# Two-layer attention, table-coded feed-forward and token-selecting block on one core: loads, zeroing and VectorE units moved

**Profile.** One profiled execution on the slowest core, in us unless ns is written; L12 is line 12 of the kernel. 1 busy time (PEld: TensorE's weight loads), 2 busy tenths in 40 slices (PEclk: granted clock), 3 DMA queues, 4 the chain that ended last, 5 costly groups with the idle time before them and its releaser, 6 DMA issues.

```text
span 926.2 us, 13521 instructions
## 1 busy us (share of the span) xinstructions
PE 866.7 (94%) x5384; PEld 723.9 (78%) x5384; DVE 687.6 (74%) x849; ACT 356.2 (38%) x676; POOL 12.9 (1%) x15
## 2 busy tenths in 40 slices
PE   7899999999889899999999999999995999896997
PEld 6798999989777688877878888888784445785996
DVE  5889898999769888898998883444453676776664
ACT  6475766756442212122121212222222012774552
POOL 1100000000000000000000000000000000000000
PEclk9899999999899999999999999999998899997999
DMA  7101111213243101010010101006435424621000
GB/s 265 40 25 64 54 34 41 64 41 100 100 158 126 34 0 35 1 34 17 17 35 10 43 0 58 1 0 261 171 125 209 163 117 161 247 92 45 1 0 23
DMA packets 25553, 69.78 MB, mean 75 GB/s; under 512 B 2976, under 2 KB 11552, under 8 KB 23328
## 3 DMA queue, kind: packets, MB, share of 16 engines
q1 hardware_dynamic: 25024, 67.52, 20.1%
q0 software_dynamic: 480, 1.57, 0.6%
HBM read 55.98 MB, written 13.11 MB: 75 GB/s over the span
## 4 chain that ended last, share of the span: by engine, by line
PE 73%; DVE 16%; issue 3%; ACT 3%; DMA 3%; POOL 0%; SPq 0%; DVEq 0%; ACTq 0%
PE PS L798 22%; PE PS L849 10%; PE PS L983 6%; PE PS L1085 5%; PE PS L642 4%; PE PS L704 4%; PE PS L927 4%; PE PS L1097 2%; PE PS L1026 2%; DVE spare L1452 2%; PE PS L657 1%; PE PS L718 1%; PE PS L727 1%; PE PS L744 1%; PE PS L755 1%
## 5 line engine op out<-in xcount | busy, mean ns | idle before, releaser
L798 PE MATMUL PS<-ys,wtabA 128*128 (+1 forms) x576 | 141.2, 402 | 12.9 <-DVE hf L1675 9.9
L798 PEld LDWEIGHTS PS<-ys,wtabA 128*128 128x128 f32 x576 | 111.8, 195 | 38.2 <-issue 13.0
L1260 ACT ACTIVATE sg<-PS 128x512 f32<-128x512 f32 x42 | 25.1, 599 | 193.0 <-PE PS L798 193.0
L798 PE MATMUL PS<-ys,wtabB 128*128 (+1 forms) x384 | 89.7, 389 | 0.0
L642 PE MATMUL PS<-xs,w_sb 128*128 128x256 f32 x672 | 84.9, 289 | 3.5 <-issue 3.5
L642 PEld LDWEIGHTS PS<-xs,w_sb 128*128 128x128 f32 x672 | 83.4, 197 | 4.8 <-issue 4.8
L798 PEld LDWEIGHTS PS<-ys,wtabB 128*128 128x128 f32 x384 | 72.1, 188 | 15.0
L1675 DVE TENSOR_TENSOR hf<-sg,PS 128x512 f32<-128x512 f32 x42 | 29.0, 690 | 51.9 <-ACT sg L1260 22.1
L849 PE MATMUL PS<-hs,wtabA 128*128 128x512 f32 x272 | 66.6, 389 | 0.0
L849 PEld LDWEIGHTS PS<-hs,wtabA 128*128 128x128 f32 x272 | 51.0, 188 | 10.8 <-issue 0.3
L1452 DVE TENSOR_SCALAR spare<-bit,lut_diff,lut_sb 128x1536 int32<-128x1536 int32 x55 | 58.8, 1087 | 0.0
(11 more groups left out here) (223 smaller groups left out, 1477.3 us busy)
## 6 DMA issues: line engine op xcount, KB each, us to landing
idx_raw<-in_idx SPq DMA_DIRECT2D x22, 384.0 KB, 3.3
y_dram<-yc SPq DMA_DIRECT2D x8, 512.0 KB, 3.6
y_raw<-y_dram SPq DMA_DIRECT2D x4, 1024.0 KB, 7.7
x<-in_xT SPq DMA_DIRECT2D x2, 2048.0 KB, 10.5
wq_sb<-in_wq SPq DMA_DIRECT2D x2, 2048.0 KB, 7.3
h_dram<-h_tile SPq DMA_DIRECT2D x16, 256.0 KB, 2.0
out_rows<-out_tile SPq DMA_DIRECT2D x16, 256.0 KB, 2.0
wo_sb<-in_wo SPq DMA_DIRECT2D x1, 4096.0 KB, 13.3
```

The source lines that it names most:

```text
L798: mm = nc.tensor.matmul(PS[:, 4 + 2 * (f % 2) + q, :], w[a][:, q * D + k * P:q * D + (k + 1) * P], ys[b][:, k, bass.ds(c * CF, CF)], start ...
```

**Old kernel.**

| what | before |
|---|---|
| TensorE matmul busy | 866.7 us (94%) |
| VectorE busy | 687.6 us (74%) |
| ScalarE busy | 356.2 us (38%) |
| GpSimd busy | 12.9 us |
| TensorE waiting for VectorE's hf | 13.3 us in 5 waits, longest 5.4 |
| TensorE waiting for VectorE's first ys | 3.0 us |
| granted clock, 30 to 60 us | 0.89 |
| granted clock, 700 to 720 us | 0.74 |
| last out_rows store, wq load, bias loads issued at | 709.78, 710.33, 712.04 us |

**Computes.**

```python
# x: 32 x 64 x 512, float32
# layer 0
q, k, v = x @ Wq.T, x @ Wk.T, x @ Wv.T              # 16 heads of 32, q scaled by min(cond, 4)
y = causal_softmax(q @ k.T / sqrt(32)) @ v @ Wo.T   # within each sequence of 64
x = x + (silu(y @ lut[gate_idx].T) * (y @ lut[up_idx].T)) @ lut[down_idx].T   # 1376 wide, lut has 16 entries
# layer 1
h = x @ W.T + ((x @ A[adapter].T) @ Bm[adapter].T) * scaling[adapter]
sel = h[top 8 of 64 tokens of each sequence by h @ w_router]      # 256 rows
a = rms_norm(sel, ln1)
q, k, v = a @ wq + bq, a @ wk + bk, a @ wv + bv     # 16 query and 8 key/value heads of 128, rotary on q and k
x1 = sel + causal_softmax(q @ k.T / sqrt(128)) @ v @ wo
z = x1 + (silu(n @ w_gate) * (n @ w_up)) @ w_down   # n = rms_norm(x1, ln2), 2048 wide
h[sel] = gate * z + (1 - gate) * sel                # gate = sigmoid(score)
return x + h
```

**Patch.** The x1 load of the first half of the tokens is cut into three parts by slices of the features, each issued as its place becomes free, and VectorE waits for it at the addition; the first half of wq is cut into four parts issued among the stores of the last four linear tiles; the zeroing of probT is shared between GpSimd and VectorE at the very start, for which the fourth raw weight buffer has moved; the splits of y take place in steps 1, 4 and 7 in place of 1, 2 and 3; the decode units are spread otherwise; in the selected-row attention the first exponentials, division and waits change order.

```diff
-        w_raw = [... enumerate((K1 + 4 * SLOT, K1 + SLOT, o, o + 8192))]
+        w_raw = [... enumerate((K1 + 4 * SLOT, K1 + SLOT, o, K3 + 139264))]
...
-        UNITS_TURN = [6, 10, 9, 10, 9, 10, 9, 4]
-        UNITS_BLOCK = [[3, 3], [5, 5, 5, 4], [4, 4, 4, 4, 3], [4, 4, 4, 4, 3], [5, 5, 5, 4], [5, 5, 5, 4],
+        UNITS_TURN = [6, 10, 9, 10, 9, 10, 6, 8]
+        UNITS_BLOCK = [[3, 2], [5, 4, 3, 4, 3], [3, 5, 4, 5, 2], [4, 5, 5, 5], [5, 5, 4, 5], [5, 4, 5, 5],
                        [4, 4, 4, 4, 3], [4, 4, 4, 4, 3]]
...
+        SPLIT_Y = {1: 1, 4: 2, 7: 3}
...
+            def load_x1(k0, k1):
+                sp.dma_start(x1[:, k0:k1, 0:TOK // 2], xT[:, k0:k1, 0:TOK // 2]).then_inc(x1_in[0], 16)
...
             for c in range(NCF - 1):
                 load_y(c)
+            sp.wait_ge(s_done, NCA)
+            load_x1(3, 4)
             store_y(NCA - 2)
             store_y(NCA - 1)
+            load_x1(0, 2)
+            sp.wait_ge(y_stored, 16 * NCA)
+            load_x1(2, 3)
             load_y(NCF - 1)
-            sp.dma_start(x1[:, :, 0:TOK // 2], xT[:, :, 0:TOK // 2]).then_inc(x1_in[0], 16)
...
+            def store_tiles(c, t):
+                n = NT * c + t
+                sp.wait_ge(h_copied, n + 1)
+                sp.dma_start(tile_rows(h_dram, n), h_tile[:, t % 2, :]).then_inc(h_stored[t % 2], 16)
+                sp.wait_ge(out_added, n + 1)
+                sp.dma_start(tile_rows(out, n), out_tile[:, t % 2, :]).then_inc(out_stored[t % 2], 16)
...
-            with sp.Fori(0, NCF) as c:
+            with sp.Fori(0, NCF - 1) as c:
                 for t in range(NT):
+                    store_tiles(c, t)
+            def load_wq(k, n):
+                cols = slice(n * NHQ * HD // 2, (n + 1) * NHQ * HD // 2)
+                sp.dma_start(wq_sb[:, k, cols], wq[:, k, cols]).then_inc(qkv_in, 16)
             sp.wait_ge(h_done, NT * (NCF - 1))
-            sp.dma_start(wq_sb[:, 0:2, :], wq[:, 0:2, :]).then_inc(qkv_in, 16)
+            load_wq(0, 0)
+            load_wq(1, 0)
+            store_tiles(NCF - 1, 0)
+            load_wq(0, 1)
+            store_tiles(NCF - 1, 1)
+            load_wq(1, 1)
+            store_tiles(NCF - 1, 2)
+            store_tiles(NCF - 1, 3)
...
# gpsimd
-            pool.wait_ge(w_lo, NPARTS)
-            nc.gpsimd.memset(probT[:, :, :, :], 0.0).then_inc(zeroed, 1)
+            nc.gpsimd.memset(probT[:, 1, :, :], 0.0).then_inc(zeroed, 1)
# vector, ahead of its first split
+            nc.vector.memset(probT[:, 0, :, :], 0.0).then_inc(zeroed_low, 1)
# scalar, copy_prob(0)
+                act.wait_ge(zeroed_low, 1)
...
# tensor, values2 of head 0, and ahead of the selected-row attention
+                    pe.wait_ge(qkv_read, 16)
-            pe.wait_ge(rt_copied, 12)
-            pe.wait_ge(qkv_read, 16)
+            pe.wait_ge(qkv_read, 15)
             for g in range(NG2):
+                if g == 0:
+                    pe.wait_ge(rt_copied, 9)
+                elif g == 1:
+                    pe.wait_ge(rt_copied, 12)
...
# scalar and vector, the steps of the first group
-                    if 1 <= n < NCF:
-                        split_y(n)
+                    if n in SPLIT_Y:
+                        split_y(SPLIT_Y[n])
# scalar, before the turned copy of r
+                if r == 11:
+                    exps2(0)
...
# vector, add_down
                 if g:
                     dve.wait_ge(acc_added, NCF * g + c)
+                elif c < NCF // 2:
+                    dve.wait_ge(x1_in[0], 48)
+                else:
+                    dve.wait_ge(x1_in[1], 16)
# vector, the first group's steps
-                    if n == GROUPS[0][1] - 1:
-                        dve.wait_ge(x1_in[0], 16)
-                    if n == 3 * GROUPS[0][1] - 1:
-                        dve.wait_ge(x1_in[1], 16)
...
             mask_and_max(1)
+            divide(0)
             with_bias(15)
-            divide(0)
```

More of the change, by code:

```diff
@@ L113, in adaln_ffn_kernel @@
         v_sb = at("v_sb", o, [2, NP_, D], F32); o += 8192
-        w_raw = [at(f"w_raw{n}", w_at, [KD, D], F32) for n, w_at in enumerate((K1 + 4 * SLOT, K1 + SLOT, o, o + 8192))]
+        w_raw = [at(f"w_raw{n}", w_at, [KD, D], F32) for n, w_at in enumerate((K1 + 4 * SLOT, K1 + SLOT, o, K3 + 139264))]
         prob = at("prob", o, [NP_, NH0, S], F32); o += 8192
@@ L270, in adaln_ffn_kernel @@
         zeroed = sem("zeroed")
+        zeroed_low = sem("zeroed_low")
         beta_ready = sem("beta_ready")
@@ L558, in tile_rows @@
                 return dram.rearrange("(n p) d -> n p d", p=P)[bass.ds(n, 1)].rearrange("a p d -> (a p) d")
-            with sp.Fori(0, NCF) as c:
-                for t in range(NT):
[L562 to L566, removed]
-            sp.wait_ge(h_done, NT * (NCF - 1))
-            sp.dma_start(wq_sb[:, 0:2, :], wq[:, 0:2, :]).then_inc(qkv_in, 16)
+            def store_tiles(c, t):
[5 more added lines that the diff above has]
+            with sp.Fori(0, NCF - 1) as c:
+                for t in range(NT):
+                    store_tiles(c, t)
+            def load_wq(k, n):
+                cols = slice(n * NHQ * HD // 2, (n + 1) * NHQ * HD // 2)
+                sp.dma_start(wq_sb[:, k, cols], wq[:, k, cols]).then_inc(qkv_in, 16)
+            sp.wait_ge(h_done, NT * (NCF - 1))
+            load_wq(0, 0)
[6 more added lines that the diff above has]
+            store_tiles(NCF - 1, 3)
             sp.wait_ge(h_done, NPAIR)
@@ L1031, in _ @@
             pe.wait_ge(ht_copied, KD)
-            pe.wait_ge(qkv_in, 64)
+            pe.wait_ge(qkv_in, 16 * 7)
             for m in range(len(QKV)):
@@ L1357, in copy_turned @@
                 nc.scalar.copy(dst, PS[:, 6 + r % 2, :].rearrange("p (h q) -> p h q", h=4)).then_inc(rt_copied, 1)
[L1359 to L1364, removed]
             def exps2(g):
@@ L1387, in _ @@
             NG2 = NHQ // HG
+            for r in range(len(ROPED)):
+                if r == 4:
+                    copy_selected(1)
+                if r == 11:
+                    exps2(0)
+                copy_turned(r)
+                if r == 4:
+                    root_selected(1)
             act.wait_ge(wo_in, 16)
-            exps2(0)
             exps2(1)
```

**Effect.** Faster: a run takes 3.5% less time than it did.

| | before | after |
|---|---|---|
| median | 927.41 us (924.95 to 928.81, 4 runs) | 894.60 us (892.87 to 895.23, 4 runs) |
| ratio, 95% interval | | 0.9646 (0.9618 to 0.9674) |
| span of the profiled execution | 926.2 us | 892.7 us |
| mean granted clock of TensorE | 0.972 | 0.989 |
| TensorE matmul busy | 866.7 us | 855.6 us |

The kernel is 32.8 us faster by the medians. The span is 33.5 us shorter: TensorE's busy time is 11.1 us less with the same 5384 matmuls, as the mean granted clock rose from 0.972 to 0.989, and its idle time is 22.4 us less.

A forecast was written before the change was run, and what follows sets the result against it. TensorE was taken to bound the kernel, busy in 866.7 of 926.2 us, with gains only where it idles or restarts slowly. Terms 12 + 7 + 5 + 2 + 5 + 4 = 35 us off 928.8 gave 893.8 us, range 884 to 907.

The forecast's parts named there:

- Half of the query weights loaded among the last stores: Before the query tiles: loading among stores of tiles 12 to 15 removes a 10.1 us wait and slow first tile, about 12 us.
- x1 loaded in parts and waited for at the addition: Feed-forward start: loading in parts and waiting at the addition removes some 5 us and a slow restart, about 7 us.
- Splits of y and decode units re-spread over the feed-forward steps: Feed-forward: attacks the other 8 us of waits for hf; 5 us counted, as TensorE comes sooner against unchanged VectorE work.
- Three units taken out of turn 6: Last turn of attention: shortens VectorE's chain to the first ys; 3.0 us of waiting, 2 counted for turn 7's four more units.
- Zeroing of probT at the start: Kernel start: zeroing in the first microseconds removes TensorE's 3.5 us wait behind a slow table entry; about 5 us with restart.
- Order of the selected-row attention: Selected-row attention: group 0's late exponentials and division cause 2.9 us of waiting; with neighbours, about 4 us gained.
- VectorE pacing the first blocks: Slower case, feed-forward: VectorE, without idle time, paces the first blocks' steps; all three parts together 933 us, slower chance 0.02.
- the output projection held up in turn 7: Slower case, attention end: turn 7's four extra units hold up the output projection; part of 933 us, slower chance 0.02.
- late stores: Slower case, end of linear tiles: weight loads delay the last stores; part of 933 us, slower chance 0.02.

**Why the prediction was right in its sum, and where a step missed.**

The prediction was 893.8 us, and 894.6 was measured, but this closeness is in part luck, as the last paragraph of this section shows. hf is the product of a step's gate and up values, hs its low half, ys the low half of y; VectorE makes them and TensorE waits for them.

**The main cause of the 32.8 us is that TensorE no longer stands idle (at most 1.2 us are left at each) at five places and no longer restarts at the low clock behind them; the largest is the seam before the query tiles**, where with the loads put back behind the last store the kernel took 906.4 us, 11.8 more, with an idle stretch of 10.24 us and a first tile of 6.37 in place of 3.44 us at a granted clock of 0.61.

- **Half of the query weights loaded among the last stores: 12 us forecast, 12.0 in the traces, 11.8 by putting it back.** The feared new wait exists but is small: the bias columns are still asked for behind the last store, and TensorE waits 1.0 us for what needs them.
- **x1 loaded in parts and waited for at the addition: 7 us forecast, 7.1 in the traces, 7.5 by putting both back.** Before, VectorE waited for the load ahead of hf, and TensorE 5.4 us for this hf. The prediction took this wait as the loss and the load's parts as a means to the same end. Both matter, in another way: with the load whole but still waited for only at the addition, VectorE did not wait for x1 at all, and TensorE still fell 3.2 us behind, because the index load queued behind the 2 MB landed 12.27 us after its issue in place of 8.68, and the decode units that wait for it stand ahead of hf and hs in VectorE's order. By difference the moved wait made some 4 of the 7 us and the parts of the load 3.
- **Splits of y and decode units re-spread over the feed-forward steps: 5 us forecast, nothing gained; this step failed.** Between the end of the x1 wait and the end of the linear tiles the changed kernel lost 1.4 us of its lead. The waits for hf other than the x1 one went from 7.9 to 9.3 us, and with the old spread of the units put back they were 9.0, so it made no difference which of the two spreads was used. With 17 of 19 units of blocks 4 to 10 cut to half of their columns, these waits vanished and the kernel took 881.4 us, 13.2 less. So the waits hang on VectorE's work for these steps, which TensorE, coming sooner by the x1 wait, now meets sooner. That no third order would have done better is not shown: between 317 and 449 us VectorE was itself idle for 14.2 of 132 us, waiting for TensorE and ScalarE. The prediction had said that VectorE's work was unchanged and then counted 5 us all the same. The new place of the y splits was not tried alone.
- **Three units taken out of turn 6: 2 us forecast, 5.3 at the first ys and -0.5 for turn 7, 4.2 by putting the spread back.** This term was mis-sized: the forecast took only the wait, 3.0 to 0.4 us, less a discount, and left out the restart. The 24 products behind the wait took 8.45 us before and 5.73 after, 2.7 us that hang on the same wait. The four more units of turn 7 cost a wait of 0.3 us for the split attention output (oT).
- **Zeroing of probT at the start: 5 us forecast, 5.8 in the traces, 6.0 by putting it back** (4.3 by the spans). With the late zeroing by GpSimd alone put back, VectorE's table entry took 4.46 us in place of 1.07 and TensorE waited 3.53. Before the change GpSimd's zeroing took 3.51 us from 26.02, and VectorE's entry, on record from 25.88, ended at 30.35, which is 0.8 us after the zeroing's end: it waited for nearly all of it and then ran. GpSimd's next zeroing, of 128x64 elements, then took 0.96 us and ended 0.1 us after the entry, where in the changed kernel it takes 0.14: the delay goes both ways. The Trainium skill, in "SBUF — State Buffer", section "Who interferes with whom", says that a VectorE instruction in a 2-port mode, which `tensor_scalar` can enter, contends with GpSimd for a shared port pair, and that the one that issues first holds the pair for its whole instruction. The trace agrees for the entry, a `tensor_scalar`, with 4.47 us against 1.07; no row names its mode.
- **Order of the selected-row attention: 4 us forecast, 5.2 in the traces, some 6 by putting it back.** The wait of 2.9 us for the normalised probabilities went, and so did the slow stretch behind it: with the old order put back the granted clock from 757 to 775 us was 0.81 in place of 1.00.

The misses were +0.8, +1.2 and +2.8 us on one side (start, attention, ys with turn 7) and -6.4 on the other (5 forecast, -1.4 measured); they nearly cancelled. The rest of the closeness is the start of the count: the forecast took 35 us off 928.8, and measured were 32.8 off 927.4. The five places by putting back, 11.8 + 7.5 + 4.2 + 6.0 + 6, make 35.5 us against 32.8, so they are close to additive, as far as ranges of some 2 us per kernel, and as much between the two sets of runs, allow. For a slower kernel the prediction had named VectorE pacing the first blocks, the output projection held up in turn 7 and late stores. The first was real, but it took 1.4 us of the lead and not the whole gain; the second cost 0.3 us. The last out_rows store was issued 2.1 us after the end of the linear tiles (693.43 against 691.37), as before (709.78 against 707.70), so the third did not occur.

**What to carry to other kernels.**

An idle stretch of TensorE costs its length and then often 1.5 to 3 us of slow products behind it, so price both: here the slow products that went made 11.1 of 33.5 us. A load that is only needed for a later operation should be waited for at that operation, and large loads should be cut or placed so that no small load that something waits for stands behind them. Before counting on another spread of an in-order engine's filler work, look whether the engine has slack in the stretch: here two spreads of the decode units gave waits of 9.0 and 9.3 us, and less work, tried as half of the columns, removed them.

**What the runs showed of the hardware beyond that.**

A restart is not slow by the length of the wait alone, for 24 products that take 5.60 us without a wait. A wait of 1.85 us (before) was followed by 7.33 us for them, and one of 2.27 us (after) too, but with x1 as before one of 2.28 us was followed by 5.73 us. At the same place of the feed-forward, a wait of 3.46 us (after) was followed by 7.10 us and one of 3.48 (x1 as before) by 8.39. Waits can thus not be priced each for itself from one trace.

GpSimd's zeroing does not hold up every VectorE instruction; this is read from the changed kernel's start. The first split of the weights, with two inputs, started at 4.63 us while GpSimd zeroed until 4.96, and took 0.69 us like its neighbours; VectorE's own zeroing of 2048 columns took 1.76 us, from 1.25 us on, beside one of GpSimd of as many columns from 1.43 on, which took 1.79 us both here and before, where VectorE was idle. The Trainium skill, in "SBUF — State Buffer", section "Who interferes with whom", has this: a VectorE instruction with two inputs in SBUF contends with a GpSimd instruction that reads SBUF, not with one that only writes it. The trace agrees, with those 0.69 us.
